# A graph and expert kernel: weight product between the counts, list ahead of the first part, rows added by PE

### What does this kernel compute?

```python
edge_index = stack([src, dst])                        # 4352 edges
# graph step 1: adj = 1 where an edge runs either way, + identity; scaled by 1/sqrt(degree) on both sides
x = x + adj @ (layernorm(x) @ L0_gnn_weight) + bias
# experts: 64 experts, each token goes to 8 of them (best 4 of 8 groups, then top 8 of sigmoid scores)
h = layernorm(x)
x = x + sum_k w[:, k] * (silu(h @ w1[e_k]) * (h @ w3[e_k])) @ w2[e_k]
# graph step 2: 32 relations made of 8 bases; messages weighted per edge, summed per target node
x = x + segment_sum((layernorm(x) @ W_rel)[etype, src] * edge_weight, dst) + bias
# binned step: the first element of each row picks one of 8 matrices
h = layernorm(x)
x = x + sum_k (bin(h[:, 0]) == k) * (h @ W[k])
```

### What does the change do?

- The chunks whose source one-hots ScalarE makes start at 22 instead of 18; VectorE makes four more.
- The product of the first half of the rows with the weight is put in four pieces behind chunks 14, 17, 20 and 29 of the counts. The transposed links are added by PE into the counts' own PSUM banks instead of by VectorE; the statistics of the gate and some small operations move ahead of the copy of the links, the bias rows between the scales and the remainders.
- The fillers ahead of the ranks become 40 (24), and 10 follow the ranks.
- The first gather takes the last third last, for all four parts of the row; VectorE makes that third behind the first one-hots instead of ahead of the ranks. The list of experts goes out ahead of the first up product, and VectorE copies it ahead of the slot weights.
- In the unit before the last, PE adds the rows of x into banks 6 and 7, and the second layer norm reads the sum there. ScalarE copies both halves of the transposed rows, now in banks 2 and 3; VectorE no longer waits for them before the first matrix's remainder, and the tables and cells of base 1 come after the remainder of base 0.

```diff
-        FROM, GROUP = 18, 4
+        FROM, GROUP = 22, 4
...
# ScalarE, second layer norm
-            sc.copy(hT3[:, 0, 0:2], ps[:, 6, :].rearrange("p (k n) -> p k n", k=2)).then_inc(s_h2Thi, 1)
+            for i in range(2):
+                sc.copy(hT3[:, 0, 2 * i:2 * i + 2], ps[:, 2 + i, :].rearrange("p (k n) -> p k n", k=2)).then_inc(s_h2Thi, 1)
             cells_hi(0)
-            cells_hi(1)
...
# VectorE, prologue
+            v_.tensor_scalar(keyb[:, 0], srcf[:, :], float(N), None, ALU.mult)
+            v_.tensor_copy(keyb[:, 1], dstf[:, :]).then_inc(s_key, 1)
+            v_.tensor_copy(pidxb, pidx[:, :])
+            v_.tensor_scalar(spen, pidx[:, :], float(FIRST), float(P), ALU.is_lt, ALU.mult)
+            dve.wait_ge(s_gate, 16)
+            link(v_.bn_stats(gstat[:, :], gate_sb))
+            link(v_.bn_aggr(gmean[:, :], gstat[:, :]))
             dve.wait_ge(s_ohread, EC)
             v_.tensor_copy(links[:, :, :], ps[:, 2:4, 0:N]).then_inc(s_lk, 1)
-            dve.wait_ge(s_gate, 16)
-            link(v_.bn_stats(gstat[:, :], gate_sb))
-            dve.wait_ge(s_lk, 1)
+            v_.tensor_scalar(gate_sb, gate_sb, gmean[:, 0:1], None, ALU.subtract).then_inc(s_gatec, 1)
             dve.wait_ge(s_lkT, 1)
-            link(v_.tensor_tensor(links[:, :, :], links[:, :, :], ps[:, 6, :].rearrange("p (t n) -> p t n", t=T), ALU.add))
             for t in range(T):
-                link(v_.tensor_scalar(adj[:, t, :], links[:, t, :], 1.0, 0.0, ALU.min, ALU.add,
+                link(v_.tensor_scalar(adj[:, t, :], ps[:, 2 + t, 0:N], 1.0, 0.0, ALU.min, ALU.add,
                                       accum_out=deg[:, t:t + 1]))
...
             v_.tensor_scalar(sel[:, :, :], rep[:, :, :], 2 * NEG, None, ALU.is_lt).then_inc(s_sel, 1)
-            dve.wait_ge(s_rest, 1)
-            dve.wait_ge(s_h1st, 2)
-            v_.tensor_tensor(hb[:, 2], h_r, hb[:, 1], ALU.subtract).then_inc(s_hb, 1)
...
             make_onehots(first_unit(0))
+            dve.wait_ge(s_rest, 1)
+            dve.wait_ge(s_h1st, 2)
+            v_.tensor_tensor(hb[:, 2], h_r, hb[:, 1], ALU.subtract).then_inc(s_hb, 1)
...
             sort_experts()
+            order_out()
             slot_weight_thirds()
             make_onehots(first_unit(1))
-            order_out()
...
# VectorE, second layer norm
             for t in range(T):
-                link(v_.tensor_tensor(xcur[:, t, :], xcur[:, t, :], ps[:, 6 + t, :], ALU.add))
-            norm_stats(2)
+                link(v_.bn_stats(stats[:, t, :], ps[:, 6 + t, :]))
+            norm_stats(2, begun=True)
...
-            dve.wait_ge(s_h2T, 1)
-            v_.tensor_copy(hT3[:, 0, 2:4], ps[:, 7, :].rearrange("p (k n) -> p k n", k=2)).then_inc(s_h2Thi, 1)
             matrix_lo(0)
             dve.wait_ge(s_h2Thi, 2)
...
             add_tables(0)
-            add_tables(1)
             cells_lo(0)
-            cells_lo(1)
...
# PE, prologue
+            XW_BEHIND = (14, 17, 20, 29)
...
             for c in range(EC):
                 count(c)
-            pe.wait_ge(s_T0sb, 1)
-            pe.wait_ge(s_w0, 16)
+                if c in XW_BEHIND:
+                    if c == XW_BEHIND[0]:
+                        pe.wait_ge(s_T0sb, 1)
+                        pe.wait_ge(s_w0, 16)
+                    xw_product(0, [XW_BEHIND.index(c)])
             pe.wait_ge(s_lk, 1)
             for t in range(T):
                 for st in range(T):
-                    last = tr(ps[:, 6, t * N + st * P:t * N + (st + 1) * P], links[:, st, t * P:(t + 1) * P], ident[:, :])
+                    last = mm(ps[:, 2 + t, st * P:(st + 1) * P], links[:, st, t * P:(t + 1) * P], ident[:, :],
+                              start=False, stop=True, skip_group_check=True)
             last.then_inc(s_lkT, 1)
-            xw_product(0)
-            xw_product(1)
+            xw_product(1, range(K))
...
-            for _ in range(24):
+            for _ in range(40):
                 mm(ps[:, 0, 0:N], identb[:, :], iota_n[:, :], start=True, stop=True)
...
             mm(ps[:, 5, 2 * E:3 * E], onesq, sel[:, 1, :], start=False, stop=True).then_inc(s_rank, 1)
+            for _ in range(10):
+                mm(ps[:, 0, 0:N], identb[:, :], iota_n[:, :], start=True, stop=True)
...
+            def first_gather():
+                unit = first_unit(0)
+                pe.wait_ge(s_P, 1)
+                for i in range(3):
+                    if i == 2:
+                        pe.wait_ge(s_hb, 1)
+                    for k in range(K):
+                        for t in range(T):
+                            last = mm(ps[:, 0, k * P:(k + 1) * P], hb[:, i, t, k::K], Pb[:, unit.u, t, :],
+                                      start=i == 0 and t == 0 and k == 0, stop=i == 2 and t == T - 1, skip_group_check=True)
+                last.then_inc(s_xgp, 1)
...
+            def add_rows():
+                for t in range(T):
+                    mm(ps[:, 6 + t, :], ident[:, :], xcur[:, t, :], start=False, stop=True, skip_group_check=True)
...
-            def unit(now, before_, following, edges=False, sort=False, keys=None):
+            def unit(now, before_, following, edges=False, sort=False, keys=None, rows=False):
                 p = now.p
+                if rows:
+                    add_rows()
                 up(now)
                 if before_ is None:
-                    expert_order()
                     pe.wait_ge(s_route, 1)
...
-            pe.wait_ge(s_hb, 1)
-            gather(first_unit(0))
+            pe.wait_ge(s_h1st, 2)
+            first_gather()
+            pe.wait_ge(s_keyrow_sb, FIRST_KEYS)
+            expert_order()
...
             for i in range(1, len(late) - 1):
-                unit(late[i], late[i - 1], late[i + 1])
+                unit(late[i], late[i - 1], late[i + 1], rows=i == len(late) - 3)
...
-            transpose_h(6, s_h2T, s_h2)
+            transpose_h(2, s_h2T, s_h2)
             first_base_product()
```

More of the change, by code:

```diff
@@ L679, in _ @@
                 split_next(b)
-                if 1 <= b < B - 1:
+                if b < B - 1:
                     cells_hi(b + 1)
@@ L751, in _ @@
                                     op0=ALU.mult, op1=ALU.add).then_inc(s_key, 1)
+            v_.tensor_scalar(keyb[:, 0], srcf[:, :], float(N), None, ALU.mult)
[5 more added lines that the diff above has]
+            link(v_.bn_aggr(gmean[:, :], gstat[:, :]))
             dve.wait_ge(s_ohread, EC)
             v_.tensor_copy(links[:, :, :], ps[:, 2:4, 0:N]).then_inc(s_lk, 1)
-            dve.wait_ge(s_gate, 16)
-            link(v_.bn_stats(gstat[:, :], gate_sb))
-            dve.wait_ge(s_lk, 1)
+            v_.tensor_scalar(gate_sb, gate_sb, gmean[:, 0:1], None, ALU.subtract).then_inc(s_gatec, 1)
             dve.wait_ge(s_lkT, 1)
-            link(v_.tensor_tensor(links[:, :, :], links[:, :, :], ps[:, 6, :].rearrange("p (t n) -> p t n", t=T), ALU.add))
             for t in range(T):
-                link(v_.tensor_scalar(adj[:, t, :], links[:, t, :], 1.0, 0.0, ALU.min, ALU.add,
+                link(v_.tensor_scalar(adj[:, t, :], ps[:, 2 + t, 0:N], 1.0, 0.0, ALU.min, ALU.add,
                                       accum_out=deg[:, t:t + 1]))
+            link(v_.tensor_scalar(q_v[:, 0:T], deg[:, :], 1.0, None, ALU.add))
+            v_.tensor_tensor(q_v[:, T:2 * T], q_t[:, 0:T], q_v[:, 0:T], ALU.mult).then_inc(s_qv, 1)
             for t in range(T):
@@ L765, in _ @@
             last.then_inc(s_adj, 1)
[L766 to L769, removed]
             dve.wait_ge(s_qv, 1)
@@ L777, in _ @@
                                     op0=ALU.add, op1=ALU.mult).then_inc(s_ysc, 1)
+            dve.wait_ge(s_ysc, 1)
             dve.wait_ge(s_b0, 16)
@@ L780, in _ @@
                 link(v_.tensor_tensor(xcur[:, t, :], xcur[:, t, :], bias0_sb, ALU.add))
-            dve.wait_ge(s_ysc, 1)
-            for t in range(T):
                 dve.wait_ge(s_y0hi, t + 1)
@@ L785, in _ @@
                                         in1=y0[:, 0, t, :].bitcast(fp32), op0=ALU.mult, op1=ALU.subtract).then_inc(s_y0lo, 1)
-            v_.tensor_scalar(keyb[:, 0], srcf[:, :], float(N), None, ALU.mult)
-            v_.tensor_copy(keyb[:, 1], dstf[:, :]).then_inc(s_key, 1)
             for t in range(T):
@@ L880, in sort_experts @@
                 link(v_.tensor_reduce(skey, sdiff, AX, ALU.add))
-                link(v_.tensor_scalar(spen, pidx[:, :], float(FIRST), float(P), ALU.is_lt, ALU.mult))
                 link(v_.tensor_scalar(sdiff[:, FIRST:E], skeys[:, FIRST:E], skey, None, ALU.is_lt))
@@ L884, in sort_experts @@
                 link(v_.tensor_tensor(srank, srank, spen, ALU.add))
-                v_.tensor_copy(pidxb, pidx[:, :])
                 v_.tensor_scalar(permb, iota_w[:, 0:E], srank, None, ALU.is_equal)
-                v_.tensor_scalar(rdiag, ident[:, 0:E], srank, None, ALU.mult)
+                v_.tensor_scalar(rdiag, ident[:, 0:E], srank, None, ALU.mult).then_inc(s_perm, 1)
```

(38 more changed lines are left out.)

### Where does the old version spend its time?

The page is one execution under the profiler, slowest core; times in us unless marked ns, Lnnn a source line. Parts: engine busy times, 40 slices in busy tenths (PEclk is TensorE's granted clock), DMA queues, the critical chain, the costliest instruction groups (busy, mean ns, idle before and its releaser), DMA issues.

```text
span 425.3 us, 7427 instructions
## 1 busy us (share of the span) xinstructions
PE 387.2 (91%) x2603; PEld 231.4 (54%) x2604; DVE 201.7 (47%) x497; ACT 127.2 (30%) x208; POOL 143.1 (34%) x254
## 2 busy tenths in 40 slices
PE   4797799999999996898599999897999999989996
PEld 3356355544555443344344454342578888768885
DVE  6778736533213322222212233212899857467662
ACT  4717132312212121111111222113365346313330
POOL 6603778977005554554545554001000000000000
PEclk9999599999999998899879999989999999999999
DMA  6999999999999999999999999999699643000001
GB/s 220 390 403 408 225 203 370 406 406 403 408 410 402 399 401 398 401 404 400 399 404 400 397 404 400 410 409 369 273 392 410 265 173 104 0 0 2 0 0 51
DMA packets 43359, 130.98 MB, mean 308 GB/s; under 512 B 10752, under 2 KB 10752, under 8 KB 42688
## 3 DMA queue, kind: packets, MB, share of 16 engines
q1 hardware_dynamic: 35712, 125.33, 77.6%
q0 software_dynamic: 6528, 4.48, 4.8%
q10 hardware_dynamic: 1088, 0.76, 0.7%
HBM read 125.68 MB, written 4.87 MB: 307 GB/s over the span
## 4 chain that ended last, share of the span: by engine, by line
PE 63%; SPq 14%; DMA 8%; DVE 6%; ACT 4%; issue 3%; DVEq 0%
PE ps L1257 16%; DMA ring<-in_L_ffn_w_dram 8%; PE ps L1219 7%; PE ps L1220 7%; PE ps L1221 7%; PE ps L1271 6%; PE ps L1230 5%; SPq L315 4%; PE ps L1281 4%; SPq L321 3%; SPq L313 3%; PE ps L1199 2%; SPq L337 2%; PE ps L1142 2%; ACT extra L532 2%
## 5 line engine op out<-in xcount | busy, mean ns | idle before, releaser
L1257 PE MATMUL ps<-ring,pair_arena 128*64 128x512 f32 (+1 forms) x512 | 100.4, 653 | 14.1 <-DMA ring<-in_L_ffn_w_dram 13.5
L1257 PEld LDWEIGHTS ps<-ring,pair_arena 128*64 128x64 f32 (+1 forms) x512 | 28.7, 135 | 72.7 <-issue 67.2
L925 DVE SCALAR_TENSOR_TENSOR pair_arena<-ps,slot_weight,pair_arena 128x256 f32<-128x256 f32 x26 | 12.6, 483 | 106.2 <-ACT pair_arena L594 106.2
L495 POOL DMA_INDIRECT cell_table<-csum_now,idx_now x34 | 53.2, 1565 | 9.1 <-issue 8.9
L1271 PE MATMUL ps<-ring,pair_arena 128*64 128x512 f32 (+1 forms) x256 | 47.9, 598 | 1.1 <-DMA ring<-in_L_ffn_w_dram 1.1
L594 ACT ACTIVATE pair_arena<-ps 128x256 f32<-128x256 f32 x26 | 10.0, 383 | 129.4 <-PE ps L1257 129.4
L1230 PEld LDWEIGHTS ps<-pair_arena 128*128 128x128 bf16 x624 | 37.0, 116 | 17.3 <-issue 17.3
L1219 PE MATMUL ps<-split_units,split_arena 128*128 128x512 f32 x112 | 43.6, 389 | 0.0
L1220 PE MATMUL ps<-split_units,split_arena 128*128 128x512 f32 x112 | 43.6, 389 | 0.0
L1221 PE MATMUL ps<-split_units,split_arena 128*128 128x512 f32 x112 | 43.6, 389 | 0.0
L1230 PE MATMUL ps<-pair_arena 128*128 128x128 bf16 x624 | 40.9, 223 | 1.6 <-DVE pair_arena L849 1.6
(11 more groups left out here) (269 smaller groups left out, 512.7 us busy)
## 6 DMA issues: line engine op xcount, KB each, us to landing
ring<-in_L_ffn_w_dram SPq DMA_DIRECT2D x192, 512.0 KB, 13.4
ring<-in_L_gnn_bases_dram SPq DMA_DIRECT2D x16, 512.0 KB, 10.5
ring<-in_L_ffn_W_dram SPq DMA_DIRECT2D x16, 512.0 KB, 8.1
cell_table<-prologue_constants SPq DMA_DIRECT2D x16, 256.5 KB
areg<-cell_table POOLq DMA_DIRECT2D x1, 2048.0 KB, 9.5
extra<-cell_table POOLq DMA_DIRECT2D x1, 2048.0 KB, 13.6
extra<-in_L_ffn_w_dram SPq DMA_DIRECT2D x3, 512.0 KB, 14.9
pair_arena<-in_L_gnn_weight_dram SPq DMA_DIRECT2D x1, 1024.0 KB, 7.6
```

The lines of the kernel that those rows point to most:

```text
L495: gp.indirect_dma_start(out=tables[odd], out_offset=bass.IndirectOffsetOnAxis(ap=idx_now[:, odd:odd + 1], axis=0), in_=csum_now[:, odd], i ...
L1257: last = mm(ps[rows, 2, :], xg[:, k, rows], w13.rearrange("p (a k m) -> p a k m", a=2, k=K)[:, :, k, :], start=k == 0, stop=k == K - 1)
```

### How fast was the old version?

| | |
|---|---|
| time, median of 3 runs (lowest to highest) | 426.11 us (424.84 to 428.12) |
| the profiled execution's own time | 427.1 us |
| its span | 425.3 us |
| mean granted TensorE clock | 0.968 |
| PE busy | 387.2 us (91%) |
| DVE / ACT / POOL busy | 201.7 / 127.2 / 143.1 us |
| moved by DMA | 130.98 MB, mean 308 GB/s |

### What happened to the run time?

The kernel now needs 0.51% less time.

With the change the kernel takes 424.3 us (median of 14 runs, 423.27 to 425.01) against 426.26 us before (14 runs): a ratio of 0.9949, 95% interval 0.9931 to 0.9967. That is 2.0 us, where 8 were forecast. The profiled execution's span is 423.1 us (425.3 before), its mean granted TensorE clock 0.975 (0.968).

What follows compares the result with a forecast made beforehand. The prediction took the kernel's middle to be bound by its stream of expert weights, so a shorter prologue counts only by an earlier restart. 426.1 less 7 (restart) less 1.2 (at the end) gave 418 us, range 414.5 to 422.5.

Steps and rivals of the forecast that it cites:

- that gap of 8.6 us is what can be won: Prologue: SyncE sends nothing from its last zero store at 47.95 us until 56.55 us; the weight stream could restart that much earlier.
- about 400 GB/s from 60 to 290 us: Middle of the kernel: the rate of the expert weight stream, taken as what binds there.
- The restart: SyncE's zero stores end at 47.95 us, plus 1.5 us of reading the list: weights restart at 49.5, 7 us earlier.
- The prologue: Up to the first up product: shorter weight product, ranks and gather let it end at about 47 instead of 54.6 us.
- PE has room: Between the counts: the weight product's first half (whole product 7.04 us) moves in there; about 3 us come off.
- The clock was kept: Added fillers should keep PE's clock: worth 2.5 us in the first up product and 1.2 in the first gather.
- the way to 431 us: Strongest way to slower: 50 fillers at half clock take 11.6 us, up ends 1.7 us later, added rows cost 3.4 us.
- Behind the experts: First matrix's remainder no longer waits for the transposes, nor the first links product for VectorE: 1.2 us.
- Adding the rows on PE: Kernel's end: takes 1.41 us from VectorE, but 26 fillers of 5.63 us end just as transposes start: yields nothing.

### Why was the prediction wrong?

The main cause: the prologue's lead was spent queueing. From 44 to 64 us the DMA engines were full of zero stores at about half the weights' rate, in both kernels, so sending the first listed weights 6.5 us earlier (50.09 instead of 56.55 us) moved the stream by little: at the end of the experts 1.2 us were left. With the zero stores and the scatter-adds left out of both kernels, the same change brought 7.0 us (422.95 to 415.99 us, for a lead that was 8.9 us there); with them 2.0 (426.26 to 424.3 us). And with the scatter-adds kept and the stores only made twice as fast, by rows of 2048 instead of 2052 bytes, the kernel with the change took 418.91 us instead of 424.3.

- **The step that failed: "that gap of 8.6 us is what can be won".** Before the change SyncE had issued its last zero store by 47.95 us and issued the next weights at 56.55 us. The prediction took the first for the end of the stores, and the time between for idle engines. The queue was handed the stores long before the engines did them. The page before showed it: the DMA line has a 9 in the fifth and sixth slice, while the rate is 225 and 203 GB/s. Busy and slow is not idle; and the "about 400 GB/s from 60 to 290 us" that the prediction gave the weights was 183 from 56 to 64 us. "DMA engines do not wait on semaphores", says the Trainium skill ("DMA: Bandwidth & Descriptors", Anatomy of one DMA — SWDGE (gpsimd) path); they just consume their queues. The section is about GpSimd's transfers, and these stores are SyncE's, but the trace agrees in this: issued by 47.95 us, and the rate stays down until about 64. The Trainium skill's "Perfetto Trace Analysis" (Identifying the Most-Contended Engine) advises HBM utilization instead of occupancy for DMA, and then a look for what binds; here the bytes alone make the stretch look half empty, and only the share of 1.15 at 213 GB/s shows that it was full.
- **The restart was forecast well and worth little.** The first listed weights were to go out at 49.5 us, 1.5 us after SyncE's last zero store; they went out at 50.09, because SyncE then waited 0.4 us more for the end of the first up product. The step from "restart 7 us earlier" to "kernel 7 us earlier" is what did not hold.
- **The prologue brought less than forecast.** The first up product was to end at 47 us and ended at 49.9. "PE has room" between the counts was too hopeful: from 13.6 to 21.6 us counts and pieces of the product follow each other without a gap, so the copy of the links came 1.4 us later than before (21.72 against 20.36), and the experts were picked only 1.6 us earlier (41.21 instead of 42.78 us), not 3. And the products for the list, placed ahead of the up product, made PE wait 1.57 us for VectorE's sort: from the gather's end to the up product it took 1.7 us, 0.7 before. Neither shortfall is the cause of the missing time: little came even of the 6.5 us that were won.
- **The clock was kept, in this execution.** With the added fillers the granted clock was 1.00 from 44 to 56 us (0.60 before); the first up product took 3.65 instead of 6.16 us and the gather 1.7 instead of 2.7, as forecast. The fillers never ran at half clock, the way to 431 us. But no run has the fillers alone, and they are no guarantee: in the kernel with rows of 2048 bytes and the same fillers the clock fell to 0.50 from 48 to 50 us, and the up product took 5.35 us.
- **Behind the experts the forecast held.** 1.2 us forecast; that part alone put into the kernel before gave 425.31 us, with 1.1 us less from the fillers behind the experts to those of the third layer norm (72.9 instead of 74.0). Adding the rows on PE brought nothing, as forecast: the 26 fillers still took 5.69 us and the transposes started right behind them. Besides, VectorE then waited 1.12 us for the square root, behind ScalarE's table load of 1.28 us.
- **The lower clock after 122 us is not the cause.** It cost PE 2.7 us of its lead, but the weights had lost theirs by 118 us already, at a granted clock of 1.00: 354 GB/s moved in the mean until then, against 350 before. Without zero stores and scatter-adds the clock fell there too (0.50 from 124 to 126 us), and the change brought 7.0 us.

### What carries over to other kernels?

Before a gap in a queue's issues is counted as idle time, look at the DMA share in the same stretch: an issue's end is not the transfer's end. Where the share is full and the rate is half, make the transfers in it cheaper before making anything ahead of them earlier; here four bytes less per row of the zero stores brought more, on top of the change (5.4 us), than the whole reordering before (2.0 us). And work placed "in PE's room" has to be counted against the pace at which the room is used up.

### What did the runs show of the hardware?

Zero stores to HBM in rows of 2052 bytes (starting at multiples of 2052) ran at about 205 GB/s with the engines full, an estimate from stretches of 183 to 226 GB/s; the same stores in rows of 2048 bytes at 402 GB/s (44 to 50 us). The number of packets on the queue is the same, 35712. Whether the row's length or where it starts makes the difference was not tried.

PE's granted clock fell to 0.50, its level of 1.2 GHz, at 122 us in the kernel after although PE showed no idle time; what it ran as the clock fell were 34 products of one column, behind 102 of 8 columns. The same products left it at 1.00 in the kernel before (122 to 130 us) and in the one with rows of 2048 bytes (118 to 130 us). Why is not shown. The first two rows are the kernel after, the last the kernel before:

```profile
120.00:122.00 2.00, 2.00 (x86) 2.00 (x83) 0.00 (x0) 0.00 (x0) 0.00 (x0) 0.94 1.04 408
122.00:124.00 2.00, 2.00 (x36) 1.99 (x34) 0.74 (x5) 0.00 (x0) 0.04 (x1) 0.50 1.01 404
...
122.00:130.00 8.00, 8.00 (x180) 6.43 (x176) 2.58 (x11) 1.65 (x4) 1.44 (x6) 1.00 1.02 407
```
